# A decoder on eight cores: where PE turns the residual in a block, and in what order a layer's gate and value products are made

**Profile.** One profiled execution on the slowest core, in us unless ns is written; L12 is line 12 of the kernel. 1 busy time (PEld: TensorE's weight loads), 2 busy tenths in 40 slices (PEclk: granted clock), 3 DMA queues, 4 the chain that ended last, 5 costly groups with the idle time before them and its releaser, 6 DMA issues.

```text
span 309.9 us, 4692 instructions; the slowest of 8 cores (309.0 to 309.9 us)
## 1 busy us (share of the span) xinstructions
PE 265.0 (86%) x1664; PEld 170.1 (55%) x1664; DVE 174.8 (56%) x514; ACT 176.3 (57%) x447; POOL 97.6 (31%) x149
## 2 busy tenths in 40 slices
PE   2998887988879888697999799979988998899886
PEld 1565454655657544244754575566456645754574
DVE  2434535345353335697369737873886388449743
ACT  1242432556757541259556946794588558756862
POOL 1010120101201010395029404920591079008800
PEclk9999999999999999999999999999999999999999
DMA  6999960041252000000041005000600060000000
GB/s 152 297 333 312 307 244 2 1 134 26 112 164 109 1 2 0 0 3 0 1 148 61 0 2 190 16 2 0 207 3 0 0 208 0 0 2 0 2 2 8
DMA packets 4633, 23.65 MB, mean 76 GB/s; under 512 B 897, under 2 KB 1793, under 8 KB 3073
## 3 DMA queue, kind: packets, MB, share of 16 engines
q1 hardware_dynamic: 4610, 23.36, 23.5%
HBM read 23.29 MB, written 0.07 MB: 75 GB/s over the span
## 4 chain that ended last, share of the span: by engine, by line
PE 37%; POOL 19%; DVE 18%; ACT 15%; issue 8%; DMA 1%; SPq 0%; POOLq 0%; DVEq 0%; ACTq 0%
PE ps L240 7%; PE ps L443 6%; POOL inv L936 6%; POOL wf L957 5%; PE ps L299 3%; ACT cc L603 3%; ACT dd L603 3%; PE ps L304 2%; PE ps L407 2%; POOL wf L961 2%; PE ps L234 2%; POOL ln_r L905 2%; ACT L645 2%; POOL inv L946 2%; PE ps L248 2%
## 5 line engine op out<-in xcount | busy, mean ns | idle before, releaser
L240 PE MATMUL ps<-ident_h 128*128 128x512 bf16 x247 | 67.6, 390 | 2.9 <-ACT cc L603 2.2
L905 POOL TENSOR_TENSOR ln_r<-mv,minus_half 128x1 f32<-128x1 f32 x25 | 13.6, 543 | 157.1 <-DVE mv L664 157.1
L936 POOL TENSOR_TENSOR inv<-ss,minus_half 128x4 f32<-128x4 f32 x42 | 42.1, 1018 | 1.0
L240 PEld LDWEIGHTS ps<-ident_h 128*128 128x128 bf16 x247 | 22.1, 102 | 24.2 <-ACT cc L603 3.6
L443 PE MATMUL ps<-pt,w 128*128 128x128 f32 x192 | 25.2, 279 | 0.0
L398 PE MATMUL ps<-wvo,xs 128*128 128x512 f32 x48 | 23.6, 593 | 0.0
L443 PEld LDWEIGHTS ps<-pt,w 128*128 128x128 f32 x192 | 23.2, 191 | 0.3
L818 DVE TENSOR_TENSOR wf<-ps,tabs 128x512 f32<-128x512 f32 x36 | 23.0, 682 | 0.0
L388 PE MATMUL ps<-w,xs 128*128 128x512 f32 x36 | 19.6, 627 | 2.0 <-DVE wf L807 2.0
L699 DVE TENSOR_TENSOR yy<-act,ps 128x128 f32<-128x128 f32 x16 | 4.6, 288 | 28.9 <-ACT act L541 21.2
L840 DVE TENSOR_REDUCE mx<-ps 128x2 f32<-128x256 f32 x48 | 18.0, 418 | 4.9 <-PE ps L429 4.1
(11 more groups left out here) (187 smaller groups left out, 561.4 us busy)
## 6 DMA issues: line engine op xcount, KB each, us to landing
w<-in_w_dram SPq DMA_DIRECT2D x6, 1557.0 KB, 8.1
wf<-in_wf_dram SPq DMA_DIRECT2D x6, 1024.0 KB, 5.2
w<-in_w_dram SPq DMA_DIRECT2D x7, 768.0 KB, 14.0
w<-in_w_dram SPq DMA_DIRECT2D x1, 576.0 KB, 5.3
qks<-in_qk_scale_dram SPq DMA_DIRECT2D x1, 384.0 KB, 19.7
cst<-in_consts_dram SPq DMA_DIRECT2D x1, 320.0 KB, 6.6
w<-in_w_dram SPq DMA_DIRECT2D x1, 192.0 KB, 4.5
tok<-in_x_dram SPq DMA_DIRECT2D x1, 64.0 KB, 1.8
```

What stands on the lines that cost most here:

```text
L240: pe.matmul(ps[bank][:, :].rearrange("p (h t) -> p h t", h=4), ident_h[:, :], ident_h[:, :].unsqueeze(1).to_broadcast([128, 4, 128]), star ...
L905: pool.tensor_tensor(ln_r[:, :], mv[:, 1:2], minus_half[:, :], ALU.pow).then_inc(sem("ln_rstd"), 1)
L936: pool.tensor_tensor(inv3[t][:, h], ss3[t][:, h], minus_half[:, :].to_broadcast([128, 4]), ALU.pow)\
```

**Timings so far.**

- time, median of 3 runs: 311.34 us (311.33 to 312.05)
- the profiled execution's own time: 311.74 us
- its span, slowest of 8 cores: 309.9 us (cores 309.0 to 309.9)
- busy share of PE / DVE / ACT / POOL: 86% / 56% / 57% / 31%
- granted PE clock: at least 0.994 of full on every core
- chain that ended last, by engine: PE 37%, POOL 19%, DVE 18%, ACT 15%, issue 8%

**Computes.**

```python
# stage 1, 8 blocks
x = _ln(attn_out + residual, ln1_s[i], ln1_b[i])
residual = x
h = gelu(x @ W1[i] + b1[i])            # 128 -> 512, tanh form
ff_out = gelu(h @ W2[i] + b2[i])       # 512 -> 128
x = _ln(ff_out + residual, ln2_s[i], ln2_b[i])
...
# stage 3, 6 layers
def ffn_layer(x, g, bln, W1, b1, W2, b2):
    mu = x.mean(-1, keepdims=True)
    var = ((x - mu) ** 2).mean(-1, keepdims=True)
    xn = (x - mu) / jnp.sqrt(var + 1e-05) * g + bln
    hg = xn @ W1 + b1                  # 128 -> 2 x 341
    a, gate = jnp.split(hg, 2, -1)
    return a * jax.nn.gelu(gate, approximate=False) @ W2 + b2
```

**Modification.** In the blocks, the transpose of the residual `x1` moves from before the four output products to behind them. In the layers, the six products go in the order g0 g1 a0 g2 a1 a2 where they went g0 g1 g2 a0 a1 a2; banks and semaphores stay as they were, as do the orders of ACT and DVE.

```diff
                 for c, b in enumerate((6, 7, 0, 1)):
                     pe.matmul(ps[b][:, 0:S], w[:, W_F1 + 128 * c:W_F1 + 128 * c + 128], x1[:, :],
                               start=True, stop=True).then_inc(sem("h_ps"), 1)
-                pe.transpose(ps[4][:, 0:D], x1[:, :], ident).then_inc(sem("res_ps"), 1)
                 for c in range(FC):
                     pe.wait_ge(sem("h_sb"), FC * n + c + 1)
                     last = pe.matmul(ps[3][:, 0:D], hh[:, c, :], w[:, W_F2 + 128 * c:W_F2 + 128 * c + 128],
                                      start=False, stop=(c == FC - 1))
                 last.then_inc(sem("f_ps"), 1)
+                pe.transpose(ps[4][:, 0:D], x1[:, :], ident).then_inc(sem("res_ps"), 1)
...
-                for half, banks in ((DI, (2, 3, 4)), (0, (6, 7, 5))):
-                    for (o, m), b in zip(DI_CHUNKS, banks):
-                        pe.matmul(ps[b][0:m, 0:S], w[:, W_G3 + half + o:W_G3 + half + o + m], xnf[:, :],
-                                  start=True, stop=True).then_inc(sem("g3_ps" if half else "a3_ps"), 1)
+                for half, c, b in ((DI, 0, 2), (DI, 1, 3), (0, 0, 6), (DI, 2, 4), (0, 1, 7), (0, 2, 5)):
+                    o, m = DI_CHUNKS[c]
+                    pe.matmul(ps[b][0:m, 0:S], w[:, W_G3 + half + o:W_G3 + half + o + m], xnf[:, :],
+                              start=True, stop=True).then_inc(sem("g3_ps" if half else "a3_ps"), 1)
```

**Effect.** The kernel needs nearly the same time, 0.27% more.

| | before | after |
|---|---|---|
| time, median of 8 runs each | 311.65 us | 312.31 us |
| ratio, 95% interval | | 1.0027 (1.0017 to 1.0036) |
| profiled execution: time, span | 311.74 us, 309.9 us | 312.83 us, 311.0 us |

The kernel became slower by 0.27%, which is 0.84 us, and the interval does not reach 1. It comes from all the other single runs; the two medians alone differ by 0.66 us. The profiled executions differ by 1.09 us; part of that lies ahead of the first block, whose second Gelu of a sum (line 541) starts at 18.6 us before and 19.3 us after on the cores shown, and the first load of the constants took 6.6 us there before and 7.4 us after.

What follows compares the result with a forecast made beforehand. ACT was taken to set the end, by Gelus in blocks and by the table load in the first five layers. Terms 0.1 + 0.3 - 0.07 = 0.3 us, halved, gave 311.5 us, likely 310.8 to 312.3.

Steps and rivals of the forecast that it cites:

- The blocks' products are paced by ACT's Gelus: Blocks: the last output product waits for ACT's last Gelu, so removing 0.11 us of transpose ahead leaves its end unchanged.
- Had PE paced them: Blocks, opposite case: output products paced by PE, so eight times 0.11 us would be won, 310.5 us.
- PE's tail slips by 0.11 us: Blocks: biases and fillers end 0.11 us later with little margin before the next norm's turn; 0.1 us over eight blocks.
- In the layers ACT's table load ends last: First five layers: the next layer's input is written when ACT's 1.28 us load ends, so an earlier a0 buys nothing.
- A late g2: Layers: g2 comes one product, 0.22 us, later and delays the table load by 0.05 to 0.08 us.
- the layers' term of the sum: First five layers: the later table load costs 0.3 us in all.
- The last layer: Last layer: no ACT work follows the Gelus, and DVE's three products end about 0.07 us sooner.
- The sum of 0.3 us: Whole kernel: 0.1 + 0.3 - 0.07 = 0.3 us slower, or 0.1%, halved because margins are as small as the terms.
- The strongest way to slower: Fillers lack room: seven blocks pay 0.11 us each, layers 0.08 us each, 1.2 us in all, 312.5 us; slower: 0.13.
- the 0.3% that the prediction held likeliest: Whole kernel: a time within 0.3% of before, chance 0.77.
- the small terms: The sum's parts: 0.1 us for blocks, 0.3 us for five layers, less 0.07 us in the last layer.

**Why the prediction was right or wrong.**

The main cause of the slowdown: in the five layers in which ACT writes the next layer's input behind a table load, the third gate product (g2) came one product, 0.22 us, later. Only 0.065 us of that was slack: ACT's third Gelu waited for g2, and the load and everything behind it came 0.155 us later in each of the five. From the first gate Gelu to the table load the changed kernel takes 1.05 us, before 0.89 us. Five times 0.155 is 0.78 us of the measured 0.84 us. With the layers' order changed alone the kernel took 312.05 us against 311.41 (ratio 1.0029, 1.0018 to 1.0039); with the transpose moved alone, 311.37 against 311.41 (1.0003). With g2 fifth of the six products instead of fourth (before it was third), and the blocks as before, it took 313.24 us, and each of the five layers 0.375 us more than before. With DVE alone writing the next layer's input, so that the load is off the path, the new order was 0.04 us per layer quicker than the old.

- *The blocks' products are paced by ACT's Gelus, so moving the transpose wins nothing there.* Right. They start earlier, and in the block looked at the last ends 1.68 us after the first Gelu began, where it ended at 1.69 us. Six of the seven block periods did not move by over 0.01 us. Had PE paced them, each would have become 0.11 us shorter.
- *PE's tail slips by 0.11 us and the fillers almost fill the margin before PE turns the normalised tile, 0.1 us in all over eight blocks.* The size was right: 0.06 us from the first to the second block, 0.02 us behind the last. The place was not read: in the block that the prediction looked at, the second, the margin held, and the first block paid. There the turn starts at 21.58 us while its weights are loaded at 21.47; before both were at 20.77. DVE's normalisation takes 0.35 us in the first block and 0.47 us in the second, so the first block wants its turn earlier and finds the fillers still running.
- *In the layers ACT's table load ends last, and an earlier first value product (a0) buys nothing in the first five.* Right, and this is where the time went: DVE's write of its half started 2.07 us after the first gate Gelu, before 2.11, but ACT's write of the other half 2.34 us after it, before 2.19.
- *A late g2 delays the load by 0.05 to 0.08 us.* Here the prediction failed: the mechanism was right, the size was a third to a half of the 0.155 us measured, so the layers' term of the sum was 0.3 us and should have been 0.78. The prediction divided the 0.88 us of three Gelus by three and had the third start 2 x 0.29 = 0.58 us after the first. But one Gelu takes 0.36 us, and successive ones overlap: their starts are (0.88 - 0.36) / 2 = 0.26 us apart, so the third started at 0.52 us and had 0.06 us less slack. In the changed kernel it starts 187.42 - 186.76 = 0.66 us after the first; 0.66 - 0.52 = 0.14 us, which with rounding is the lateness of the load. The Trainium skill, page ScalarE: Activation LUTs, section What ACT_TABLE_LOAD costs, says that back-to-back activations overlap by about 93 ns; the trace agrees, with 0.36 - 0.26 = 0.10 us. The same section of the Trainium skill gives a table load about 1,283 ns and a drain of about 1,380 ns besides at every switch: the load's 1.28 us here agree, the drain does not show, as ACT's write starts 0.01 us behind the load.
- *The last layer, which has no ACT work behind its Gelus, wins 0.07 us.* It won 0.04 us. DVE starts its first product sooner, but its third waits for the third Gelu: the three take 1.01 us where they took 0.86, so of the 0.19 us won at their start (0.48 us behind the first Gelu, before 0.67) 0.04 us are left at their end.
- *The sum of 0.3 us was halved, to 311.5 us.* No row supported that. The unhalved sum, with the measured 0.155 us in its layers' term, is 0.1 + 0.78 - 0.07 = 0.8 us, close to the measured 0.84. The time of 312.31 us came out just above the range, which ended at 312.3. Of the 0.8 us between 311.5 and 312.31, 0.3 us is the base: the prediction counted from 311.34 us, the median of three runs, and the median of eight is 311.65. The ratio of 1.0027 lies inside the 0.3% that the prediction held likeliest, but only just, with an interval up to 1.0036; that is no support for the small terms.
- *The strongest way to slower: seven blocks pay 0.11 us each for fillers without room, the layers 0.08 us each, 312.5 us.* The time came near this, but not for its reason: by the traces the blocks paid 0.08 us in all and the five layers 0.155 us each.

**What to carry to other kernels.**

Before a product is put in front of another, read who is waiting for both: an operand that lets one engine start early is worth nothing when another engine's chain, here Gelus and a table load, ends last, and each place that this chain's last operand loses first uses up its slack and then delays the chain by a whole product. Take the slack from the starts of the operations and not from a group's sum divided by its count, because the last one's full duration sits in the sum. When slack and delay are of similar size, a small error doubles the result: here 0.03 us for each of two operations, in a delay of 0.14 us, and it counts once for each layer.

**What was not expected of the hardware.**

In the last block the residual's transpose, moved behind the products, is followed directly by products that hold 64 rows of weights. There DVE's addition starts 0.55 us after ACT's Gelu has started, on the median core, and 0.31 us in the seven other blocks and in all blocks of the kernel before; the run with the transpose moved alone shows the same 0.55 us. The timeline of the changed kernel there:

```profile
108.57 0.27 PE L306 MATMUL ps<-cst,x 128*128 128x128 f32 x1
108.77 0.28 ACT L541 ACTIVATE act<-ps 128x128 f32<-128x128 f32 x1 [0.58 <-PE ps L303]
...
108.77 1.16 PE L271 MATMUL ps<-wf 64*128 64x128 f32 x16
...
109.32 0.29 DVE L699 TENSOR_TENSOR yy<-act,ps 128x128 f32<-128x128 f32 x1 [2.91 <-ACT act L541]
```

The transpose is shown as ended at 108.84 and the Gelu at 109.05, yet the addition starts at 109.32. Of the 0.24 us at most 0.02 us reach the layers: before, PE came to the product that reads the normalised tile (line 326) 0.40 us after DVE had written it, on the core shown, and after the change 0.16 us after. Why DVE starts late there was not tried; a late signal of the transpose would fit.
